# Where the groups of an edge sort are worked off: two per mixing tile and twelve in the perceptron, in place of one and thirty-six

**Profiler page.** How to read it: one execution, slowest core, us unless ns; L and a number is a source line. 1 busy time by engine, 2 the same in 40 slices (tenths; PEclk the granted TensorE clock), 3 DMA queues, 4 the chain that set the end, 5 groups by cost and what they waited for, 6 DMA issues and landing times. The chain is left out here.

```text
span 2311.7 us, 41203 instructions
## 1 busy us (share of the span) xinstructions
PE 1987.4 (86%) x12158; PEld 1683.2 (73%) x12159; DVE 1393.0 (60%) x3030; ACT 604.6 (26%) x1984; POOL 944.5 (41%) x839
## 2 busy tenths in 40 slices
PE   6499899979888888872499999994989579999997
PEld 3397799856666666652499999992556579999997
DVE  8967755268888888877533333334854555555453
ACT  0032333322222222222133333332423211111111
POOL 0233322067777777740234444430111134444443
PEclk9899999979999999995599999997989589999999
DMA  7911000033232323232612222217100712122211
GB/s 218 159 42 34 30 22 23 9 81 62 51 60 51 60 51 59 51 21 91 195 30 34 36 35 35 36 26 248 47 0 1 208 24 34 31 35 32 35 31 18
DMA packets 210521, 135.45 MB, mean 59 GB/s; under 512 B 140732, under 2 KB 190101, under 8 KB 210326
## 3 DMA queue, kind: packets, MB, share of 16 engines
q1 hardware_dynamic: 160320, 81.68, 14.0%
q0 software_dynamic: 40576, 52.03, 13.5%
q10 hardware_dynamic: 9558, 0.90, 0.3%
HBM read 91.31 MB, written 45.09 MB: 59 GB/s over the span
## 5 line engine op out<-in xcount | busy, mean ns | idle before, releaser
L1067 POOL DMA_INDIRECT D_hg<-table,D_pay x440 | 415.3, 944 | 139.0 <-issue 117.6
L1163 PE MATMUL bank<-D_val,D_hot 128*125 128x325 f32 x880 | 282.8, 444 | 5.4 <-issue 3.1
L1831 PEld LDWEIGHTS bank<-E_xT,E_w 128*128 128x128 f32 x2240 | 260.8, 193 | 2.8
L1831 PE MATMUL bank<-E_xT,E_w 128*128 128x128 f32 x2240 | 261.1, 276 | 0.0
L1117 DVE TENSOR_TENSOR G_agg<-G_agg,bank 125x325 f32 x440 | 215.3, 489 | 38.8 <-DVE G_agg L1117 23.3
L591 POOL DMA_INDIRECT slots<-A_sorted,A_dest_i x104 | 103.3, 994 | 310.4 <-DVE A_sorted L319 281.5
L1652 POOL DMA_INDIRECT out_dram<-E_y,M_place x56 | 133.7, 2388 | 224.5 <-DVE E_sel L1665 206.7
L1711 PEld LDWEIGHTS bank<-E_xT,E_w 128*128 128x128 f32 x1792 | 210.3, 193 | 2.8
L1652 POOL DMA_INDIRECT sums<-E_y,M_place x56 | 119.7, 2138 | 222.6 <-DVE E_sel L1665 170.2
L1711 PE MATMUL bank<-E_xT,E_w 128*128 128x128 f32 x1792 | 210.5, 276 | 0.0
L1724 PE MATMUL bank<-M_w_out,E_hT 128*128 x896 | 202.8, 379 | 1.2 <-DVE E_y L1750 1.2
(11 more groups left out here) (392 smaller groups left out, 3281.6 us busy)
## 6 DMA issues: line engine op xcount, KB each, us to landing
W_w_in<-in_L_ffn_w_T SPq DMA_DIRECT2D x32, 341.0 KB
W_w_in<-in_L_ffn_W_T SPq DMA_DIRECT2D x16, 512.0 KB
M_w_out<-in_L_ffn_W_T SPq DMA_DIRECT2D x8, 1024.0 KB
slots<-A_work SPq DMA_DIRECT2D x8, 935.0 KB, 10.2
D_pay<-slots SPq DMA_DIRECT2D x110, 68.0 KB, 2.1
D_hg<-table,D_pay POOLq DMA_INDIRECT x440, 2.5
A_pay<-in_edge_attr SPq DMA_DIRECT2D x16, 400.0 KB, 5.7
xn_rows<-R_xn SPq DMA_DIRECT2D x10, 560.0 KB
```

Of the source, the lines that this page charges most:

```text
L1067: gp.indirect_dma_start(hg[:, b, j, :], None, g["table"], bass.IndirectOffsetOnAxis(ap=pay[:, b, j, AT + 1:PAY].bitcast(I32), axis=0)).the ...
L1163: pe.matmul(bank[4 + j][0:P, 0:VW], hot[:, b % VR, j, :], val[:, b % VR, j, :], start=True, stop=True).then_inc(s_main, 1)
L1831: pe.matmul(out, w13[:, b, c, part, m * 128:(m + 1) * 128], xT[:, b, c, :], start=c == 0, stop=c == 1)
```

**Old kernel.**

- median of 3 runs: 2308.87 us (2308.07 to 2310.31)
- profiled execution: 2313.41 us, span 2311.7 us, granted clock 0.933
- the first stage, `front`: about 0 to 465 us of the span
- mixing loop (`attend`): about 207 to 269 us
- perceptron loop (`mlp`): about 271 to 463 us
- in 207 to 273.5 us: PE busy 58.33, DVE 59.97, ACT 17.82, POOL 25.21 us of 66.5
- in 286 to 413 us: PE busy 127.00, DVE 72.85, ACT 47.06, POOL 32.00 us of 127
- VectorE's part of one group: 0.69 us (L309), 0.86 us (L311), 0.16 us (L319), each slightly overlapping the next

**Computes.**

```python
xn = _layernorm(x)
x = x + _L0_gnn_ref(xn, ..., edge_index) + _L0_mix_ref(xn[None], ...)[0]

def _L0_mix_ref(x, ...):
    qkv = x @ w_qkv + b_qkv                     # q, k, v by head
    attn = softmax(einsum('bhnd,bhne->bhde', k * scale, v), axis=-1)
    x = x + einsum('bhde,bhne->bhnd', attn, q)  # the mixing tiles
    h = _layernorm(x) * norm_g + norm_b
    h = gelu(h @ w_fc1 + b_fc1) @ w_fc2 + b_fc2 # the perceptron tiles
    return x + h
```

**Change tried.** The mixing tiles work off two groups each, with the group numbers moved accordingly; the group behind the mixing loop goes; the perceptron begins at group 92 and has groups in its first six tiles. VectorE's loop over the sorted perceptron tiles is written out. What is computed stays the same.

```diff
-    BODY_AT, FOLD_AT, ATTEND_AT, MLP_AT = 12, 38, 42, 68
+    BODY_AT, FOLD_AT, ATTEND_AT, MLP_AT = 12, 38, 42, 92
     SORT_T = (GN - MLP_AT) // 2
...
             def attend(t, b):
-                sort_step(t + ATTEND_AT + 2, b)
+                sort_step(t * 2 + ATTEND_AT + 2, 0)
                 if inside(t - 1, T):
                     row_stats(t - 1)
+                sort_step(t * 2 + ATTEND_AT + 3, 1)
                 v.wait_ge(s_b_mm, t + 1)
                 v.tensor_tensor(tile_of(x1, t)[:, 0:D], ps_h[b][0:P, 0:D], c0b[0:P, :], ALU.add).then_inc(s_b_x1, 1)
             over_tiles(v, attend)
             row_stats(T - 1)
-            sort_step(ATTEND_AT + T + 2, 1)
...
-            over_tiles(v, mlp_out, SORT_T - 1, 3)
+            for t in range(SORT_T - 1):
+                mlp_out(t, t % 2)
             for t in range(SORT_T - 1, T):
                 mlp_out(t, t % 2)
...
             def attend(t, b):
                 if not at_last(t):
                     turn(t + 1, 1 - b)
-                sort_group(pe, k, ps_sort, t + ATTEND_AT, b)
+                sort_group(pe, k, ps_sort, t * 2 + ATTEND_AT, 0)
                 pe.wait_ge(s_b_xT, t + 1)
                 if t > 1:
                     pe.wait_ge(s_b_x1, t - 1)
                 for c in range(KC):
                     mm = pe.matmul(ps_h[b][0:P, 0:D], xT[:, b, c, :], c0[:, c, :], start=c == 0, stop=c == 1)
                 mm.then_inc(s_b_mm, 1)
+                sort_group(pe, k, ps_sort, t * 2 + (ATTEND_AT + 1), 1)
             turn(0, 0)
             for t in range(T):
                 attend(t, t % 2)
-            sort_group(pe, k, ps_sort, ATTEND_AT + T, 1)
...
             def attend(t, b):
                 act.wait_ge(s_b_tr, t + 1)
                 act.copy(xT[:, b, :, :], ps_t[b][:, 0:256].rearrange("p (c q) -> p c q", c=2)[:, :, 0:P]).then_inc(s_b_xT, 1)
-                evict_group(act, k, ps_sort, s_scat, t + ATTEND_AT, b)
+                evict_group(act, k, ps_sort, s_scat, t * 2 + ATTEND_AT, 0)
+                evict_group(act, k, ps_sort, s_scat, t * 2 + (ATTEND_AT + 1), 1)
             over_tiles(act, attend)
-            evict_group(act, k, ps_sort, s_scat, ATTEND_AT + T, 1)
```

**Effect.** The kernel now needs 1.7% more time.

The changed kernel takes 2349.56 us (median of 4 runs, 2348.91 to 2354.51) against 2309.59 us for the kernel before (median of 4 runs, 2308.07 to 2312.43): ratio 1.017, 95% interval 1.0156 to 1.0184. It is slower by 40 us. The profiled execution has a span of 2352.7 us.

A forecast was written before the change was run, and what follows sets the result against it. The prediction took the row buffer's round through its scatter to bound mixing tiles at about 4.1 us: 46 us lost there, less 14 us from the perceptron and 1.5 us for the group behind the loop, +31 us, so 2339 us (2326 to 2352).

The forecast's parts named there:

- the group behind the loop: After the mixing loop: the one group left there goes too, giving back about 1.5 us.
- case of late scatters: Mixing tiles: if scatters land later, a tile takes 4.5 us and the kernel loses 41 us.
- What a perceptron tile gives back: Perceptron: two groups cost only 1.17 us a tile (7.82 against 6.65 us); twelve tiles give 14 us back.
- the mixing loop would be set by the row buffer and its scatter: Mixing tiles: a buffer's round, 1.83 us to scatter start plus 2.4 us to landing, partly overlapped, sets about 4.1 us.
- The mis-sized term: Mixing stage: 25 tiles grow from 2.24 to 4.1 us each, adding 46 us.
- VectorE's and TensorE's own limits: Mixing tiles with two groups: VectorE would need about 3.7 us, TensorE 3.4 us; VectorE alone as limit gives +21 us.
- The strongest way to the other side: TensorE alone sets mixing tiles (3.4 us), perceptron tiles lose 2.3 us each: about 2308 us, no change; within 0.2% 0.03.

**Why the prediction was right.**

The forecast was 2339 us (2326 to 2352), slower, as 46 us lost in the mixing loop, 14 us won in the perceptron and 1.5 us for the group behind the loop. Measured: 2349.56 us, 40 us slower. The direction and the mechanism held; the largest term was too small. The kernel came out close to the prediction's own case of late scatters (4.5 us a tile, +41 us), but with a mean tile of 4.66 us.

**The main cause.** Two groups a tile turn a loop that was full on VectorE and TensorE (a mean of 2.41 us a tile) into one of 4.66 us: 24 x 2.25 = 54 us. The stretch up to the first mixing addition grew by 4.2 us, the perceptron tiles that lost their groups gave back 13.9 us and the stretch with the group behind the loop 1.1 us; that makes 43 us at the end of the stage, of which 40 are left in the kernel. Of the 54 us, 24 x (3.61 - 2.41) = 29 us stay when the waits are taken out: with two pairs of row buffers and two PSUM banks the tile still takes 3.61 us, with VectorE busy 74.54 of 75 us. The other 24 x (4.66 - 3.61) = 25 us are waits.

**What a perceptron tile gives back: right.** The step said that two groups cost 1.17 us there, from tiles of 7.82 and 6.65 us. After the change the same two intervals stand in the trace, 7.81 and 6.65 us, and twelve tiles gave 13.9 us. TensorE's part of two groups is about 2.3 us (an estimate: with TensorE full, a second group took the mixing tile from 2.24 to about 3.4 us). About half of it was filling idle time, most of it a wait for ScalarE (0.89 us ahead of the first layer's matmuls in the unsorted tiles) that opens as soon as the groups go. The group behind the mixing loop was put at 1.5 us and gave 1.1 us.

**That the mixing loop would be set by the row buffer and its scatter: right, but not alone.** The step took one buffer's round, 1.83 us to the start of the scatter and 2.4 us to landing, overlapped a little, as 4.1 us. In the changed kernel the eviction waits 59.2 us for scatters (14.8 us before). Casting the row numbers before the next preparation instead of behind it, with the same operations on every engine, brought the tile from 4.66 to 3.92 us and the kernel from 40 to 27 us above the one before. Four row buffers instead of two: 3.93 us, 24 us above. A second bank, with two row buffers: 4.04 us, 25 us above. Each change alone takes 0.6 to 0.7 us off the tile, four row buffers and the second bank together 1.05 us (3.61 us, 18 us above). So neither limit by itself makes 4.66 us: the round through the row buffer alone leaves 4.04 us, the bank's handshake alone 3.93 us. The two lie on one round through sort, preparation and cast on VectorE, scatter, landing, eviction and next sort, and cost more together than the longer of them.

**The mis-sized term: 4.1 us a tile, measured 4.66 us.** 25 x (4.1 - 2.24) = 46 us was forecast for the loop and 54 us came, and 4.2 us more up to its first addition. The baseline was off too, the other way: 2.24 us is an undisturbed tile of the kernel before, its mean is 2.41 us. For undisturbed tiles of the changed kernel 4.1 us is about right (the third to the sixth interval take 4.16 to 4.27 us); the mean is higher. The traces show three things that the step left out; no run took out one of them by itself, so their shares are read from the tiles and not shown by an experiment. First, with one bank a late eviction holds up the next sort too. In the kernel with the second bank and two row buffers, 21 of 48 scatters of the loop were slow to issue (1.47 to 1.50 us instead of 0.97), and still only one tile took more than 4.16 us. Second, not every scatter lands in 2.4 us: in the changed kernel, from 256 us on, every second tile has one that GpSimd issues in 1.49 us and that lands after 2.9 us, and the tile after it takes 4.75 to 5.04 us, while the others there take 4.10 to 4.19 us (one 4.50). Third, two very late landings (4.4 and 4.0 us). The first, from a scatter issued at 214.13 us, stopped TensorE for 2.41 us, and then its clock fell. Columns of the first fence: start us, us, engine line op out<-in xcount [idle before <-releaser]; of the second: stretch, its length, then PE, PEld (weight load), DVE, ACT and POOL busy (x), PEclk, DMA share, GB/s.

```profile
219.08 1.40 PE L350 MATMUL bank<-A_masked,A_block_hot 128*128 128x170 f32 x8 [2.41 <-ACT A_sorted L359]
...
221.92 2.25 PE L350 MATMUL bank<-A_masked,A_block_hot 128*128 128x170 f32 x8
```

```profile
215.00:219.00 4.00, 1.62 (x11) 1.40 (x10) 2.56 (x6) 0.37 (x2) 1.07 (x2) 1.00 0.16 48
219.00:224.00 5.00, 4.92 (x20) 4.57 (x21) 2.34 (x6) 0.50 (x2) 1.94 (x2) 0.66 0.06 17
```

The granted clock was 1.00 in 215 to 219 us, with TensorE busy 1.62 of 4 us, and 0.66 on average in the 5 us after, so part of them at the lower of its two levels (1.2 instead of 2.4 GHz). The tiles there took 5.28 and 6.75 us; in the last tile (6.49 us) TensorE waited 2.26 us for an eviction and the granted clock was 0.61 in the 4 us after. Together these three cost about 18.5 - 3 x 4.4 = 5 us over the others. The kernel before has a landing of 4.4 us in its mixing loop as well, and there the two tiles concerned took 3.16 and 2.90 us instead of 2.24, at a granted clock of 1.00. What made those scatters late is open.

The Trainium skill bears on two of these links. Its page "DMA: Bandwidth & Descriptors", section "Anatomy of one DMA — SWDGE (gpsimd) path", puts about 2.0 us of fixed time on a DMA, most of it the confirmation of the write. The trace agrees with that order of size: a median of 2.4 us from issue to landing for 128 rows of 170 values. And its page "Perfetto Trace Analysis", section "Matmuls", advises to let independent groups rotate through different PSUM banks, so that one's evacuation overlaps the next one's matmuls; here the second bank took the tile from 4.66 to 4.04 us. No run here measured two halves of one bank: by the page "PSUM — Partial Sum Buffer" of the Trainium skill, section "PSUM bank collisions raise a hardware error", two engines must not access one bank within the same partition at the same time, and the sort and the eviction would do that.

**VectorE's and TensorE's own limits: right in order, VectorE's a little high.** The prediction had 3.7 us for VectorE and 3.4 us for TensorE. Without waits VectorE's tile was 3.56 us; with one of its two maskings cut to 40 of 680 elements most tiles took 3.35 to 3.45 us with TensorE full (busy 73.67 of 75 us).

**The strongest way to the other side did not come about.** It needed TensorE alone to set the mixing tile (3.4 us) and the perceptron to give back 2.3 us a tile. With the whole computation in place the mean mixing tile was never below 3.61 us, and the perceptron gave 1.16 us a tile. Even with both waits out the kernel was 18.2 us slower than before.

**What to carry to other kernels.**

Work that fills another engine's wait is cheap where it stands: here it cost 1.2 us for two groups in the perceptron and 2.25 us for one in a loop that was already full on two engines, so read the interval with and without the work at both places before moving it. When the same buffer comes round once instead of every second iteration, add up its whole round, including what the program order puts between its steps; if two shared resources (a bank and a row buffer) lie on one round, they can cost more together than the longer of them alone (4.66 us against 4.04), and relaxing either one takes out more than half of the waits. Size such a round with the mean interval and the late landings in the trace, not with an undisturbed interval and the median landing alone. The cheapest cut here was an order: the cast that lets the scatter go, ahead of 1.4 us of preparation for a later group, shortened the tile as much as twice the buffers did (3.92 and 3.93 us) and the kernel by 13 us instead of 16.

**What the hardware showed that was not expected.**

How long GpSimd takes to issue the same scatter depended on where the issue began between VectorE's operations. In the mixing loop of the kernel before every issue took 0.97 us. In the changed kernel and in that with the second bank, issues that began 0.03 to 0.05 us after the start of a VectorE one-hot operation took 1.47 to 1.50 us (256.03 and 256.07 us, 250.40 and 250.43 us). With the cast ahead each issue begins 0.3 to 0.4 us after that start; all took 1.16 to 1.23 us, and the median landing was 2.7 instead of 2.4 us. With four row buffers the issues took anything from 0.97 to 1.60 us.

These durations have one pattern. Taken together, the changed kernel and four kernels made from it (cast ahead, four row buffers, second bank, and the last two together) have 117 issues between 205 and 330 us that began 0.02 to 0.6 us after the start of a one-hot operation. All 117 ended 1.5 us after that start (1.51 to 1.55 us), whenever they had begun; the masking behind the one-hot operation ends at about the same time. Three issues that began within 0.01 us of the start took 0.97 us, and those that began more than 1.3 us after it took 0.96 to 0.99 us. In the run where every second masking was cut to 40 elements the mean issue was 1.02 us (42.70 us for 42 in 215 to 290 us), against 1.25 us (51.31 us for 41) with the full masking. That VectorE's preparation holds up the issue fits all of this, but no run moved the issue alone, and by what means it would do so is open.
